# Row sums of the second layer norm issued two feature groups later in a scan and feed-forward layer

**Profiler page.** The page is one execution under the profiler, slowest core; times in us unless marked ns, Lnnn a source line. Parts: engine busy times, 40 slices in busy tenths (PEclk is TensorE's granted clock), DMA queues, the critical chain, the costliest instruction groups (busy, mean ns, idle before and its releaser), DMA issues.

```text
span 689.5 us, 4721 instructions; the slowest of 8 cores (676.7 to 689.5 us)
## 1 busy us (share of the span) xinstructions
PE 467.4 (68%) x1510; PEld 160.4 (23%) x1540; DVE 236.9 (34%) x356; ACT 120.6 (17%) x179; POOL 101.8 (15%) x76
## 2 busy tenths in 40 slices
PE   1455575634787757647889575666879666669895
PEld 0112131201223222112323222211323222213231
DVE  0553212133465121144465212143555212147222
ACT  1200111220231111210122111210032111211210
POOL 4000101112500010113500101012600010114000
PEclk9757878755789787665989888756989888879998
DMA  8999800052000000061200000043110000000303
GB/s 163 182 161 167 137 0 0 0 150 33 0 1 0 1 0 0 0 154 30 109 14 0 1 0 0 1 121 62 62 60 1 0 1 0 0 0 1 123 0 122
DMA packets 18231, 32.06 MB, mean 46 GB/s; under 512 B 656, under 2 KB 4752, under 8 KB 18208
## 3 DMA queue, kind: packets, MB, share of 16 engines
q0 software_dynamic: 9584, 14.98, 14.2%
q1 hardware_dynamic: 8624, 16.79, 7.3%
HBM read 38.35 MB, written 8.39 MB: 68 GB/s over the span
## 4 chain that ended last, share of the span: by engine, by line
PE 51%; DVE 16%; DMA 13%; POOL 6%; ACT 5%; issue 5%; another core or an unknown queue 2%; DVEq 0%; ACTq 0%; POOLq 0%
PE ps_kv L418 12%; PE ps_a L437 8%; DMA xbf<-xT 7%; PE ps_kv L729 6%; DMA wq_bf<-wqT 6%; POOL x_sb L517 5%; DVE y_sb L460 5%; PE ps_a L834 4%; PE ps_q L494 3%; DVE y_sb L505 3%; PE ps_kv L834 3%; ACT tbf L532 3%; PE ps_rep L539 2%; PE ps_a L729 2%
## 5 line engine op out<-in xcount | busy, mean ns | idle before, releaser
L418 PE MATMUL ps_kv<-hbf,wq_bf 128*128 128x512 bf16 x250 | 96.6, 536 | 17.4 <-DVE hbf L881 7.4
L517 POOL TENSOR_TENSOR x_sb<-x_sb,y_sb 128x512 f32<-128x512 f32 x32 | 40.3, 1260 | 446.7 <-DVE y_sb L505 446.7
L539 PE MATMUL ps_rep<-tbf,statc 128*1 128x512 bf16 x32 | 17.4, 545 | 112.6 <-ACT tbf L532 112.6
L460 DVE TENSOR_TENSOR_SCAN y_sb<-asig,carry,ps_kv 128x512 f32<-128x512 f32 x24 | 30.7, 1280 | 157.9 <-ACT asig L449 157.9
L437 PE MATMUL ps_a<-hbf,wq_bf 128*128 128x512 bf16 x253 | 68.3, 417 | 5.5 <-DVE wq_bf L199 5.2
L494 PE MATMUL ps_q<-hbf,wq_bf 128*128 128x512 bf16 x248 | 71.0, 434 | 0.6 <-issue 0.3
L729 PE MATMUL ps_kv<-hbf,w_bf 128*128 128x512 bf16 x186 | 47.3, 402 | 3.8 <-DVE x_sb L848 3.2
L418 PEld LDWEIGHTS ps_kv<-hbf,wq_bf 128*128 128x128 bf16 x256 | 30.2, 125 | 80.7 <-issue 74.2
L449 ACT ACTIVATE asig<-ps_a 128x512 f32<-128x512 f32 x32 | 19.1, 597 | 166.7 <-PE ps_a L437 166.7
L291 PE MATMUL ps_q<-xbf,statc 128*1 128x512 bf16 x32 | 14.4, 623 | 43.9 <-DMA xbf<-xT 43.9
L532 ACT ACTIVATE tbf<-x_sb 128x512 bf16<-128x512 f32 x32 | 20.1, 629 | 128.0 <-POOL x_sb L517 128.0
(11 more groups left out here) (84 smaller groups left out, 431.3 us busy)
## 6 DMA issues: line engine op xcount, KB each, us to landing
x_sb<-xT SPq DMA_DIRECT2D x4, 2048.0 KB, 13.3
outT<-x_sb SPq DMA_DIRECT2D x4, 2048.0 KB, 6.5
wq_bf<-wqT POOLq DMA_DIRECT2D x3, 2048.0 KB, 40.1
xbf<-xT POOLq DMA_DIRECT2D x3, 1024.0 KB, 15.7
w_bf<-w1p POOLq DMA_DIRECT2D x1, 2048.0 KB, 64.9
w_bf<-w2p POOLq DMA_DIRECT2D x1, 2048.0 KB, 75.9
xbf<-xT POOLq DMA_DIRECT2D x2, 512.0 KB, 11.9
wg_bf<-wgp POOLq DMA_DIRECT2D x1, 256.0 KB, 76.0
```

What stands on the lines that cost most here:

```text
L418: ii = tensor.matmul(ps_kv[:, j % 2, :], wq_bf[:, k, (8 + j) * 128:(9 + j) * 128], hbf[:, k, :], start=(k == 0), stop=(k == KC - 1))
L460: s_dve.inc(vector.tensor_tensor_scan(y_sb[:, j, :], asig[:, j % 2, :], ps_kv[:, j % 2, :], init, ALU.mult, ALU.add))
L517: ii = gpsimd.tensor_tensor(x2buf(c)[:, j, :], x_sb[:, j, :], y_sb[:, j, :], ALU.add)
L539: ii = tensor.matmul(ps_rep[0:1, 0, :], statc[:], tbf[:, k, :], start=(k == 0), stop=(k == KC - 1))
```

**Old kernel.**

| | before |
|---|---|
| time, median of 2 runs | 690.61 us (689.45 to 691.76) |
| the profiled execution's own time | 691.09 us |
| its span, slowest core | 689.5 us (676.7 to 689.5 over the cores) |
| busy: PE, DVE, ACT, POOL | 467.4, 236.9, 120.6, 101.8 us |
| chain that ended last | PE 51%, DVE 16%, DMA 13%, POOL 6%, ACT 5%, issue 5% |
| sigmoid (L449), scan (L460), multiply by q (L505), mean of one | 597, 1280, 691 ns |
| table load behind the last sigmoid's group (L211) | 1.28 us |
| granted TensorE clock, 208 to 221 us | 1.00, PE busy 12.95 of 13.00 us |
| granted TensorE clock, 221 to 244 us | 0.78, PE busy 15.53 of 23.00 us |

**Computes.**

```python
def layer(x):                                  # x: 8 x 2048 x 1024
    h = rmsnorm(layernorm(x)) * gamma
    q, kv, a = split(einsum('bnd,ed->bne', h, w_qkva), 3)
    a = sigmoid(a)
    y = scan(y[t] = a[t] * y[t-1] + kv[t])      # along the tokens
    x = x + q * y
    z = layernorm(x)                            # needs mean and mean square of each token's row
    gate = softmax(z @ Wg + bg)                 # 8 experts
    h1 = relu(einsum('bsd,edh->bseh', z, W1) + b1)
    return x + sum_e gate[e] * (h1[e] @ W2[e] + b2[e])
```

**Patch.** In `emitB`, the cast, the sum and the square of a group (`emit_cs`) are emitted four groups behind its kv and a, not two, and the sum of squares (`emit_s2b`) five behind, not three. The order at the end of the loop is changed accordingly. The q matmuls, the multiply and the residual add stay where they were; no instruction is added or removed.

```diff
                 if j >= 2:
                     emit_q(c, j - 2)
-                    emit_cs(c, j - 2)
-                if j >= 3:
-                    emit_s2b(c, j - 3)
+                if j >= 4:
+                    emit_cs(c, j - 4)
+                if j >= 5:
+                    emit_s2b(c, j - 5)
             emit_q(c, KC - 2)
+            emit_cs(c, KC - 4)
+            emit_q(c, KC - 1)
+            emit_cs(c, KC - 3)
+            emit_s2b(c, KC - 5)
             emit_cs(c, KC - 2)
-            emit_q(c, KC - 1)
+            emit_s2b(c, KC - 4)
             emit_cs(c, KC - 1)
-            emit_s2b(c, KC - 3)
-            emit_s2b(c, KC - 2)
-            emit_s2b(c, KC - 1)
+            for k in range(KC - 3, KC):
+                emit_s2b(c, k)
```

**After the run.** Faster: a run takes 22.4% less time than it did.

The kernel takes 539.25 us (median of 13 runs) where the kernel before took 690.47 us (median of 10): a ratio of 0.776, 95% interval 0.774 to 0.779. Medians here are over all runs, but the ratios leave out runs in a slower state of the chip, which any kernel can meet and which took six of the 13 (up to 585.53 us); the other seven have a median of 537.04 us. The profiled execution took 537.04 us, with a span of 535.5 us on its slowest core.

The account below looks back on a forecast made before the run. The prediction took TensorE, in program order, to stall at each row sum and then run slow; without stalls a step takes about 5.7 us. Savings of 72 + 34 + 32 = 138 us gave 552 us, range 535 to 580.

Parts of the forecast that it names:

- The wait: In the loops, at the row-sum matmul: 20 stalls of 3.6 us before the last gate groups go, 72 us of waiting.
- The clock: In the loops, matmuls right behind a stall regain full clock: 20 times 1.7 us, 34 us given back.
- The tail: End of each chunk, five casts and squares on ScalarE behind a table load: 13 us, now 21; 32 us gained in all.
- The rest: After each tail, statistics and load of the next chunk: begin that much earlier and stay as long as they are.
- The strongest way to the other side: In the loop, TensorE without rest held at the lower clock: a step of some 11 us, kernel near 680 us.

**Why the prediction was right.**

The main cause of the measured outcome is that TensorE no longer stands still behind the chain of multiply, add and cast before each row-sum matmul, which adds a feature group to the sums for the second layer norm: its idle time there fell from 112.6 to 14.2 us, and because it no longer stands still it keeps its full clock, by which all its matmuls together are 54.5 us shorter. The kernel went from 690.47 to 539.25 us, 151 us less; the prediction said 552 us, 138 us less. Between the two profiled executions it is 154 us, and the terms below add up to that. In them a loop is a chunk's eight feature groups up to the last matmul for a, the input of the sigmoid, and a tail is what follows up to the last sum of squares.

- **The wait.** The prediction said that TensorE works in program order, so that a matmul whose input is not there holds up the kv matmuls that need nothing from it, and counted 72 us for the 20 waits within the loops. The trace bears out both: these waits were 72.7 of the 112.6 us, and none is left in the loops. The Trainium skill, "PSUM — Partial Sum Buffer", section "Engine vs sequencer instructions", says that matmuls start and complete in program order, and the trace agrees: for the 3.65 us of one such wait no later matmul ran. When only the cast was put back to its old place on ScalarE, with the row sum left late on TensorE, the loops of chunks 1 to 3 stayed at 39 us. It was TensorE's place in line that counted, not ScalarE's.
- **The clock.** The prediction added 1.7 us a wait, 34 us in the loops, for matmuls that run slow after TensorE has stood still. The mechanism was right: with the waits of the old kernel filled by 512 extra matmuls, and as long as ever, it took 642.18 us, not 690.0, at a granted clock of 1.00 in the loop of chunk 1, where the old kernel had 0.81. The size was somewhat small: with the waits filled the four loops took 256.1 us, not 296.6, which is 40.5 us for 20 waits, or 2.0 us a wait. The prediction took only the eight kv matmuls right behind the row sum; the timeline of the kernel before shows that the low clock also took in the sums ahead of that group (0.63 us here, 0.38 at full clock) and, here and in some other steps, a part of the a group behind it (2.41 us, not 1.89):

```profile
259.13 0.63 PE L559 MATMUL ps_rep<-tbf,statc 128*1 128x512 bf16 x1
259.70 3.60 PE L418 MATMUL ps_kv<-hbf,wq_bf 128*128 128x512 bf16 x8
263.09 2.41 PE L437 MATMUL ps_a<-hbf,wq_bf 128*128 128x512 bf16 x8
```

- **What was not counted.** The loops gave 120.5 us where 106 (72 and 34) were counted. The clock makes 6.5 us of the difference and the waits 0.7; some 7 us are left. By the timeline of the changed kernel a row sum with a sum of squares lengthens a step by some 0.6 us, and two such pairs a chunk moved from the loop into the tail: an estimate of 5 us for the four chunks. The prediction left this out.
- **The tail.** The prediction said that ScalarE would bound the end of each chunk with a table load, five casts and five squares, 13 us instead of 21. The tails are 12.8 to 13.0 us where they were 21.0 to 22.3: 35.6 us in sum for 32 predicted. With the table load moved behind the last square the tails fell to some 11.5 us, which shows that it stood in that chain. But ScalarE worked for only 7.83 us in the 13 us from the end of the loop of chunk 1, and TensorE for 9.43: in the middle of the tail ScalarE waits for row sums that stand behind TensorE's last q groups. The prediction did not have that, so that its 13 us came out so close is in part luck.
- **The rest.** The statistics, the load of the next chunk and the experts were to stay as they are. They nearly did: 305.8 us before, 307.7 us after, outside loops and tails.
- **The strongest way to the other side.** It was that TensorE, always busy, would be held at its lower clock, near 680 us. It did not happen: the stretch of 35 us in which it was busy all the time was granted a clock of 1.00, in the profiled execution on all eight cores.

**What to carry to other kernels.**

Emit a matmul that needs a result of another engine so many steps later that the way through the other engines fits in: here one step of 5.8 us was enough for a chain of 3.6 us, and a second brought nothing that the times show. Where TensorE is the bottleneck, price a wait at the idle time and at the slow matmuls behind it (here 3.6 and 2.0 us); read the second from the whole run of matmuls until the duration is back to its best, not from the first group alone. Work that is put off comes back at the end of the loop: look at which engines drain it, and move what is not needed there, such as a table load, out of its way. Put off only what has to be: with the cast left two groups behind and the sum alone late, the tails were 11.0 to 11.4 us, not 13, and the loops of chunks 1 to 3 as short.

**What the runs showed of the hardware.**

TensorE finished sooner with more to do: 512 extra matmuls in its waits made the kernel 48 us faster (690.0 to 642.18 us). In the loop of chunk 1 the granted clock was 1.00, the upper level, where with empty waits it had been 0.81.

The load of a table on ScalarE took 1.28 us and started 0.07 us after the sigmoid ahead of it had ended (209.21 + 0.60 and 209.88 us), and the cast behind it came 1.41 us after the load began. The Trainium skill, "ScalarE: Activation LUTs", section "What ACT_TABLE_LOAD costs", gives the same 1283 ns, and a drain of about 1380 ns beside it, 2.66 us in all. The drain does not show here, neither ahead of the load (0.07 us) nor behind it (the cast's 1.41 us hold the load itself, 1.28 us). With the load moved away, the tails became 1.2 to 1.7 us shorter.
